# One hybrid transformer stack on one core: q, k and v projected from plain 32-bit operands, values for two units in one matmul, the out projection in the bank of oT

## The chip, the cores and the metric

The kernel runs on one core of one Trainium2 chip. The time is the device time of one execution in microseconds (us), the median of three runs where runs are compared. The engines are named as the profile names them: PE is TensorE (matmuls), PEld its weight loads, DVE is VectorE, ACT is ScalarE, POOL is GpSimd, SP issues the transfers.

## The reference

Two attention blocks (self attention with relative positions, then cross attention) over 32 sequences of 128 tokens by 128 features come first, the last term of the reference is a stack of six layers of local attention and a gated feed forward. The change is in those six layers:

```
def attn_layer(x, Wqkv, qs, ksc, Wo):
    qkv = x @ Wqkv                       # x (32, 128, 128), Wqkv (128, 3072)
    q, k, v = split(qkv) into 16 heads of 64
    q = l2norm(q) * qs
    k = l2norm(k) * ksc
    q, k = rotary with scale (q), 1/scale (k)
    out = local_attention(q, k, v)       # band of 32 tokens, softmax
    return out @ Wo                      # (1024, 128)
for i in range(6):
    x = attn_layer(shift_tokens(x), Wqkv[i], q_scale[i], k_scale[i], Wo[i]) + x
    x = ffn_layer(shift_tokens(x), ...) + x
```

All of it is 32-bit floating point.

## The kernel before

One program per engine, joined by semaphores. Part 1 (the first two attention blocks) runs over the 32 sequences. Then a hardware loop runs over the six layers; each layer is an attention stage and a feed forward stage. The stream lives in SBUF as `zS`, feature by token, one batch (sequence) after another.

The attention stage works in units of four heads of one batch: 4 units to a batch, 128 units to a layer. `pipeline` writes each engine's stream as a loop over k with `emit(k, i, on)`, eight units to a loop body; `on(d)` is the piece that works on the unit d steps back. One pass of k is called a step here. On PE a step is, in this order:

- q and k of unit k (`on(0)`), one bank of 512 columns, called **qk** below;
- four transposes of rotated q and k (`on(5)`, L972), **T1**;
- four score products (`on(6)`, L981), **S**;
- four products of v and transposed probabilities into `oT_ps` (`on(9)`, L990), **PV**;
- the value projection (`on(2)`), 256 columns, **v**;
- four transposes of the probabilities (`on(8)`, L1004), **T2**;
- in every fourth step the out projection of the batch just finished (`on(10)`, L1012), eight products, **WO**.

Projections use `split_product` (L456 to L458): an operand is held as a rounded part (type F32R) and a rest, and three F32R products are summed in PSUM. ACT writes the rounded part of the shifted batch (`xs_hi`, `round_batch`), POOL the rest (`xs_lo`, `round_rest`); POOL also splits Wqkv of the next layer in eight pieces during the feed forward stage (`split_wqkv`, L1379 and L1381), and that of layer 0 in part 1. The raw weights land in `own_crossed`, which is scratch of the attention stage. The score, PV, WO, mean and w2 products take plain 32-bit operands; the profile shows each of these as two MATMUL records.

ACT in a step: Ln and Exp for the norms (odd k), copy of T1's bank (`qkT`), copy of `oT_ps`, Square of q and k, copy of v to `v_sb`, four Exp of the softmax (L1061). DVE in a step: two rotary products (L1085, L1087), in one step of four the residual add of WO's result (L1094, `res`), the sum of squares (L1099), the reciprocal `ri` (L1102), four masked score copies with row maxima (L1108), the copy of T2's bank (L1115). POOL in a step: `rot` times norm (L1139), sum of the rotary halves (L1145), clamp (L1151), probabilities times `ri` (L1155).

`v_ps` and `y_ps` (WO's result) share bank 2, `oT_ps` is bank 3. A bank is not written by PE while another engine reads it, which sets two of the waits:

```
                if on(10) and (k - 10) % UB == UB - 1:
                    pe.wait_ge(L["oT"], n(10) + 1)
                    if on(2):
                        pe.wait_ge(L["v"], n(2) + 1)
```

Of the kernel before, what the change touches and what calls it, by code (L numbers as in the profile page):

```python
# [127 lines left out]
def build(nc, x, ctx_in, mask, w_qs, w_ks, w_vs, w_rel, emb_bias, pos_bias, w_out0, b_out0,  # L128
# [4 lines left out]
    with ctx:  # L133
# [730 lines left out]
        xs_hi = sb("xs_hi", [128, 2, T], F32R)  # L864
        xs_lo = sb("xs_lo", [128, 2, T], F32R)
        xs = (xs_hi, xs_lo)
# [39 lines left out]
        v_ps, y_ps = banks[2][:, 0:G * DL], banks[2][:, 256:256 + T]  # L906
        oT_ps = banks[3][:, 0:2 * T]
# [9 lines left out]
        def layer_loads(sp):  # L917
            def load_attention(l):

                if not isinstance(l, int):  # L920
# [654 lines left out]
```

## Time and profile before

| | |
|---|---|
| median of 3 runs | 4431.28 us (4424.67 to 4432.01) |
| the profiled execution | 4431.28 us, its span 4429.5 us |
| PE busy | 4092.6 us, 92% |
| DVE busy | 3591.9 us, 81% |
| ACT busy | 3076.9 us, 69% |
| POOL busy | 3008.9 us, 68% |
| mean granted PE clock | 0.976 |

Part 1 takes the first 767 us, each layer after it some 606 us, of which the attention stage is some 530 us. Busy time is counted per engine; matmuls overlap one another, so what a group of matmuls costs PE is read here from start to start in the timeline, and not from its busy time. The profiled execution is the median run.

### The profile page before, as it was taken

The numbers are of one execution on the slowest core, as the hardware profiler recorded it, in microseconds if no ns is written. First come the engines' busy times: TensorE is split into PE (matmuls) and PEld (weight loads), VectorE is DVE, ScalarE is ACT, GpSimd is POOL, SyncE is SP. The second block draws the span as 40 slices with busy tenths as digits, with TensorE's granted clock in tenths as the row PEclk, the third lists the DMA queues.
The fourth block names the chain that finished last, engine by engine and source line by source line (L and its number), as shares of the span: only waits on it lengthen the run. The fifth ranks groups of instructions, "written<-read, shape, count | busy, mean of one in ns | idle before, by whom it ended". The sixth has DMA issues, their size and how long they took to land.

```text
span 4429.5 us, 114498 instructions
## 1 busy us (share of the span) xinstructions
PE 4092.6 (92%) x32016; PEld 3272.5 (74%) x32016; DVE 3591.9 (81%) x12077; ACT 3076.9 (69%) x11581; POOL 3008.9 (68%) x3393
## 2 busy tenths in 40 slices
PE   7888887999999999989999999999899999999998
PEld 5777775777776777757777767777577777677775
DVE  5666674988878888869888788888688887888885
ACT  1554454888865888838888558888388885688883
POOL 2333332888865888838888568888288885688881
PEclk9999997999999999999999999999999999999998
DMA  4222221000000000000000000000000000000000
GB/s 142 78 83 85 78 77 50 1 0 0 0 20 7 0 0 0 0 26 1 0 0 0 20 7 0 0 0 0 26 1 0 0 0 20 7 0 0 0 0 20
DMA packets 75917, 82.97 MB, mean 19 GB/s; under 512 B 13622, under 2 KB 69396, under 8 KB 74836
## 3 DMA queue, kind: packets, MB, share of 16 engines
q1 hardware_dynamic: 75732, 80.87, 5.7%
q8 instruction: 71, 1.16, 0.1%
q14 instruction: 114, 0.93, 0.1%
HBM read 45.33 MB, written 35.52 MB: 18 GB/s over the span
## 4 chain that ended last, share of the span: by engine, by line
PE 57%; DVE 17%; ACT 14%; issue 9%; POOL 2%; DMA 1%; ACTq 0%; DVEq 0%; SPq 0%; POOLq 0%; PEldq 0%
PE bank L1012 9%; PE bank_pair L981 7%; PE bank L990 6%; PE bank L456 6%; PE bank L972 4%; PE bank L1004 4%; PE bank L458 4%; PE bank L457 4%; ACT sq L1051 4%; ACT p L1061 3%; DVE own_crossed L1085 3%; DVE own_crossed L1087 2%; DVE ss L1099 2%; DVE p L1108 2%; PE bank_pair L1196 2%
## 5 line engine op out<-in xcount | busy, mean ns | idle before, releaser
L1061 ACT ACTIVATE p<-p,mx 128x128 f32<-128x128 f32 x3072 | 1198.1, 404 | 14.3 <-DVE mx L1108 14.2
L1145 POOL TENSOR_TENSOR rot<-own_crossed 128x512 f32<-128x512 f32 x768 | 983.9, 1281 | 28.9 <-DVE own_crossed L1087 28.9
L1155 POOL TENSOR_TENSOR p<-p,ri 128x512 f32<-128x512 f32 x768 | 801.3, 1043 | 53.6 <-DVE ri L1102 53.6
L1139 POOL TENSOR_TENSOR rot<-rot,rn 128x512 f32<-128x512 f32 x768 | 803.9, 1047 | 0.0
L1108 DVE CUSTOM_DVE_ANT_0 p<-bank_pair,band_f 128x128 f32<-128x128 f32 x3072 | 694.7, 283 | 80.2 <-issue 75.3
L456 PE MATMUL bank<-wqkv_hi,xs_lo 128*128 128x512 f32 (+1 forms) x1536 | 670.4, 436 | 38.4 <-POOL xs_lo L1128 23.8
L1041 ACT ACTIVATE qkT<-bank 128x512 f32<-128x512 f32 x768 | 454.4, 592 | 328.1 <-PE bank L972 327.8
L1061 ACT ACTIVATION_READ_ACCUMULATOR p<-p,mx 128x1 f32 x3072 | 620.1, 202 | 0.0
L1115 DVE COPY pTl<-bank 128x512 f32<-128x512 f32 x768 | 531.1, 691 | 102.3 <-PE bank L1004 100.6
L981 PE MATMUL bank_pair<-qkT 64*128 64x128 f32 x6144 | 550.4, 298 | 3.6 <-DVE mx L1108 2.8
L1085 DVE TENSOR_TENSOR own_crossed<-bank,rot_tab 128x512 f32<-128x512 f32 x768 | 524.3, 683 | 11.2 <-ACT sq L1051 10.4
L1099 DVE TENSOR_REDUCE ss<-sq 128x8 f32<-128x512 f32 x768 | 521.1, 679 | 5.4
L458 PE MATMUL bank<-wqkv_hi,xs_hi 128*128 128x512 f32 (+1 forms) x1536 | 524.7, 342 | 0.0
L457 PE MATMUL bank<-wqkv_lo,xs_hi 128*128 128x512 f32 (+1 forms) x1536 | 524.2, 341 | 0.0
L1087 DVE TENSOR_TENSOR own_crossed<-bank,rot_x 128x512 f32<-128x512 f32 x768 | 523.3, 681 | 0.0
L990 PE MATMUL bank<-pTl,v_sb 128*64 128x128 f32 x6144 | 508.7, 287 | 4.7 <-DVE pTl L1115 4.7
L981 PEld LDWEIGHTS bank_pair<-qkT 64*128 64x128 f32 x6144 | 403.5, 187 | 136.9 <-issue 136.9
L1051 ACT ACTIVATE sq<-bank 128x512 f32<-128x512 f32 x768 | 457.5, 596 | 37.9 <-PE bank L458 37.7
L1004 PE MATMUL bank<-ident,p 128*128 128x128 f32 x3072 | 467.6, 275 | 16.8 <-DVE zS L1094 15.2
L1012 PE MATMUL bank<-oT,wo 128*128 128x128 f32 x3072 | 396.4, 283 | 91.7 <-ACT v_sb L1056 88.8
L1012 PEld LDWEIGHTS bank<-oT,wo 128*128 128x128 f32 x3072 | 365.3, 195 | 131.7 <-issue 121.0
L972 PE MATMUL bank<-ident,rot 128*128 128x128 f32 x3072 | 461.3, 272 | 0.1
(195 smaller groups left out, 7520.9 us busy)
## 6 DMA issues: line engine op xcount, KB each, us to landing
pos_scratch<-pos_sb SPq DMA_DIRECT2D x32, 1020.0 KB, 4.3
sc<-pos_scratch SPq DMA_DIRECT2D x32, 512.0 KB, 4.0
own_crossed<-in_L_ffn_Wqkv SPq DMA_DIRECT2D x6, 1536.0 KB, 6.6
ctx_sb<-in_ctx SPq DMA_DIRECT2D x32, 128.0 KB, 3.4
wo<-in_L_ffn_Wo SPq DMA_DIRECT2D x6, 512.0 KB, 7.2
mrow<-in_mask_BxS_fk SPq DMA_DIRECT2D x1, 2048.0 KB, 7.7
x_all<-in_x SPq DMA_DIRECT2D x4, 512.0 KB, 8.8
out<-res SPq DMA_DIRECT2D x8, 256.0 KB, 2.3
```

Source lines behind the costliest of these rows:

```text
L456: nc.tensor.matmul(out_ap, lhsT[1], rhs[0], start=True, stop=False)
L457: nc.tensor.matmul(out_ap, lhsT[0], rhs[1], start=False, stop=False)
L458: return nc.tensor.matmul(out_ap, lhsT[0], rhs[0], start=False, stop=True)
L981: last = nc.tensor.matmul(s_ps[:, h % 2, h // 2 * T:(h // 2 + 1) * T], qkT[r, j, h // 2, :], qkT[r, j, 2 + h // 2, :], start=True, stop=True)
L990: last = nc.tensor.matmul(oT_ps[rows, h // 2 * T:(h // 2 + 1) * T], v_sb[:, (k - 9) % 8, h, :], pTl[:, (k - 9) % 2, h, :], start=True, sto ...
L1012: last = nc.tensor.matmul(y_ps, wo[:, c, :], oT[:, slot, c % 2 * T:(c % 2 + 1) * T], start=(c == 0), stop=(c == OUT_CHUNKS - 1))
L1061: last = nc.scalar.activation(p[:, j, h, :], p[:, j, h, :], ACT.Exp, bias=mx[:, j, h:h + 1], scale=-1.0, accum_out=psums[:, j, h:h + 1])
L1085: nc.vector.tensor_tensor(own[:, j4, :, :].rearrange("p (a h) n -> p a h n", a=2), banks[j][:, :].rearrange("p (a h n) -> p a h n", a=2, h=G),
L1108: last = nc.vector.tensor_tensor_reduce(p[:, (k - 6) % 4, h, :], s_ps[:, h % 2, h // 2 * T:(h // 2 + 1) * T], band_f[:, :], -1.0, -3 * MAS ...
L1139: nc.gpsimd.tensor_tensor(rot[:, j4, :, :], rot[:, j4, :, :], rn[:, jr, (k - 4) % 2, :].unsqueeze(2).to_broadcast([128, 2 * G, DL]), ALU.m ...
L1145: nc.gpsimd.tensor_tensor(rot[:, j4, :, :], own[:, j4, :, :], crossed[:, j4, :, :], ALU.add).then_inc(L["rot0"], 1)
L1155: nc.gpsimd.tensor_tensor(p[:, j, :, :], p[:, j, :, :], ri[:, j, :].unsqueeze(2).to_broadcast([128, G, T]), ALU.mult).then_inc(L["pn"], 1)
```

## The change

Wqkv is loaded straight into one buffer `wqkv`, and no engine splits it. ACT copies the shifted batch into one plain buffer `xs`. q and k of a unit are one plain product, and v is one plain product of 512 columns for two units, in every odd step at `on(3)`. ACT copies v for two units at once. WO's result moves from bank 2 to bank 3, beside `oT_ps`; WO then waits for the copies of oT instead of the copy of v, and PV of the step after WO waits for the residual add. On DVE the wait for S moves ahead of the reciprocal.

```
-        wqkv_hi = sb("wqkv_hi", [128, 3, INNER], F32R)
-        wqkv_lo = sb("wqkv_lo", [128, 3, INNER], F32R)
+        wqkv = sb("wqkv", [128, 3, INNER])
...
-                if isinstance(first, int) and first + k < 4:
-                    if first + k == 0:
-                        wait_apart(pool, L["w_attn"], 16 * ATTN_LOADS)
-                    split_wqkv(pool, 0, 2 * (first + k))
-                    split_wqkv(pool, 0, 2 * (first + k) + 1)
...
-        v_ps, y_ps = banks[2][:, 0:G * DL], banks[2][:, 256:256 + T]
-        oT_ps = banks[3][:, 0:2 * T]
+        v_ps = banks[2]
+        oT_ps, y_ps = banks[3][:, 0:2 * T], banks[3][:, 2 * T:3 * T]
...
-                    split_product(banks[k % 2][:, :].rearrange("p (a n) -> p a n", a=2), [x[:, k // UB % 2, :] for x in xs],
-                                  [w[:, 0:2, g * G * DL:(g + 1) * G * DL] for w in wqkv]).then_inc(L["proj_qk"], 1)
+                    nc.tensor.matmul(banks[k % 2][:, :].rearrange("p (a n) -> p a n", a=2), xs[:, k // UB % 2, :],
+                                     wqkv[:, 0:2, g * G * DL:(g + 1) * G * DL], start=True, stop=True).then_inc(L["proj_qk"], 1)
...
-                    pe.wait_ge(L["v"], n(9) + 1)
+                    pe.wait_ge(L["v"], P + 4 * i + (k - 9) // 2 + 1)
                     if reused(first, k, 9, 1):
                         pe.wait_ge(L["oT"], n(9))
+                    if on(11) and (k - 11) % UB == UB - 1:
+                        pe.wait_ge(L["res"], NB + batch_of(i, k, 11) + 1)
...
-                if on(2):
-                    if reused(first, k, 2, 1):
-                        pe.wait_ge(L["v"], n(2))
-                    g = (k - 2) % UB
-                    split_product(v_ps, [x[:, (k - 2) // UB % 2, :] for x in xs], [w[:, 2, g * G * DL:(g + 1) * G * DL] for w in wqkv]).then_inc(L["proj"], 1)
+                if on(3) and k % 2 == 1:
+                    m = P + 4 * i + (k - 3) // 2
+                    if reused(first, k, 3, 2):
+                        pe.wait_ge(L["v"], m)
+                    g = (k - 3) % UB
+                    nc.tensor.matmul(v_ps[:, :], xs[:, (k - 3) // UB % 2, :], wqkv[:, 2, g * G * DL:(g + 2) * G * DL], start=True, stop=True).then_inc(L["proj"], 1)
...
                     pe.wait_ge(L["oT"], n(10) + 1)
-                    if on(2):
-                        pe.wait_ge(L["v"], n(2) + 1)
+                    if on(9):
+                        pe.wait_ge(L["oT"], n(9) + 1)
...
-                nc.scalar.activation(xs_hi[:, j, :], shifted(b, 1).rearrange("p a n -> p (a n)"), ACT.Copy).then_inc(L["xs_hi"], 1)
+                nc.scalar.activation(xs[:, j, :], shifted(b, 1).rearrange("p a n -> p (a n)"), ACT.Copy).then_inc(L["xs"], 1)
...
-                    nc.scalar.activation(v_sb[:, (k - 2) % 8, :, :].rearrange("p h n -> p (h n)"), v_ps, ACT.Copy).then_inc(L["v"], 1)
+                    nc.scalar.activation(v_sb[:, (k - 3) % 8:(k - 3) % 8 + 2, :, :].rearrange("p u h n -> p (u h n)"), v_ps[:, :], ACT.Copy).then_inc(L["v"], 1)
...
+                if on(6):
+                    if reused(first, k, 6, 4):
+                        dve.wait_ge(L["T2"], n(6) - 3)
+                    if on(7):
+                        dve.wait_ge(L["S"], n(6) + 1)
+                    else:
+                        wait_apart(dve, L["S"], n(6) + 1)
                 if on(7):
                     dve.wait_ge(L["exp"], n(7) + 1)
                     nc.vector.reciprocal(ri[:, (k - 7) % 4, :], psums[:, (k - 7) % 4, :]).then_inc(L["ri"], 1)
                 if on(6):
-                    if reused(first, k, 6, 4):
-                        dve.wait_ge(L["T2"], n(6) - 3)
-                    wait_apart(dve, L["S"], n(6) + 1)
...
-            def round_rest(b, j):
-                wait_apart(pool, L["xs_hi"], NB + b + 1)
-                nc.gpsimd.tensor_tensor(xs_lo[:, j, :], shifted(b, 1).rearrange("p a n -> p (a n)"), xs_hi[:, j, :].bitcast(F32), ALU.subtract).then_inc(L["xs"], 1)
...
-            nc.gpsimd.tensor_copy(hi, raw).then_inc(L["wqkv_hi"], 1)
-            pool.wait_ge(L["wqkv_hi"], l * QUADS + e + 1)
-            nc.gpsimd.tensor_tensor(lo, raw, hi.bitcast(F32), ALU.subtract).then_inc(L["wqkv_split"], 1)
```

On PE, in the loop body of the attention stage, the step with an out projection stands in a row like this, from PV to qk of the next step; first before (L990 is PV, L456 to L458 with 256 columns v, L1004 T2, L1012 WO, L456 to L458 with 512 columns qk):

```order
L990 MATMUL bank<-pTl,v_sb 64x128 [waits l_oT,l_v,l_pT]
L990 MATMUL bank<-pTl,v_sb 64x128 x3
L456 MATMUL bank<-wqkv_hi,xs_lo 128x256 [waits l_v]
L457 MATMUL bank<-wqkv_lo,xs_hi 128x256
L458 MATMUL bank<-wqkv_hi,xs_hi 128x256
L1004 MATMUL bank<-ident,p 128x128 [waits l_pT,l_pn]
L1004 MATMUL bank<-ident,p 128x128 x3
L1012 MATMUL bank<-oT,wo 128x128 [waits l_v,l_oT]
L1012 MATMUL bank<-oT,wo 128x128 x7
L963 REGISTER_ALU
L456 MATMUL bank<-wqkv_hi,xs_lo 128x512 [waits l_own_crossed]
```

and now (L980 is PV, L989 v, L995 T2, L1003 WO, L953 qk):

```order
L980 MATMUL bank<-pTl,v_sb 64x128 [waits l_oT,l_v]
L980 MATMUL bank<-pTl,v_sb 64x128 x3
L989 MATMUL bank<-wqkv,xs 128x512 [waits l_v]
L995 MATMUL bank<-ident,p 128x128 [waits l_pT,l_pn]
L995 MATMUL bank<-ident,p 128x128 x3
L1003 MATMUL bank<-oT,wo 128x128 [waits l_oT]
L1003 MATMUL bank<-oT,wo 128x128 x7
L951 REGISTER_ALU
L953 MATMUL bank<-wqkv,xs 128x512 [waits l_own_crossed]
```

Three value products have become one that is twice as wide and stands in every second step only, and WO's wait names oT alone. In the step after it the wait for the residual add stood between PV and v:

```order
L990 MATMUL bank<-pTl,v_sb 64x128 [waits l_oT,l_v,l_pT]
L990 MATMUL bank<-pTl,v_sb 64x128 x3
L993 ISA
L456 MATMUL bank<-wqkv_hi,xs_lo 128x256 [waits l_v,l_res]
L457 MATMUL bank<-wqkv_lo,xs_hi 128x256
L458 MATMUL bank<-wqkv_hi,xs_hi 128x256
L1004 MATMUL bank<-ident,p 128x128 [waits l_pT,l_pn]
```

and now it stands ahead of PV, in a step without v:

```order
L969 MATMUL bank_pair<-qkT 128x128 x3
L977 ISA [waits l_oT,l_v,l_pT]
L980 MATMUL bank<-pTl,v_sb 64x128 [waits l_res]
L980 MATMUL bank<-pTl,v_sb 64x128 x3
L995 MATMUL bank<-ident,p 128x128 [waits l_pT,l_pn]
```

The wait moved ahead by PV's four products. On DVE, in the step with the residual add, before (L1094 is the add, L1099 the sum of squares, L1102 the reciprocal, L1108 the masked scores):

```order
L1094 ISA [waits l_WO]
L1094 TENSOR_TENSOR zS<-bank,zS 64x128
L1094 ISA
L1094 TENSOR_TENSOR zS<-bank,zS 64x128
L1099 TENSOR_REDUCE ss<-sq 128x8
L1102 RECIPROCAL ri<-psums 128x4 [waits l_exp]
L1108 ISA p,mx<-bank_pair,band_f 128x128 [waits l_T2,l_S]
L1108 ISA mx 128x1
```

and now (L1084, L1089, L1099, L1102 in the same roles):

```order
L1084 ISA [waits l_WO]
L1084 TENSOR_TENSOR zS<-bank,zS 64x128
L1084 ISA
L1084 TENSOR_TENSOR zS<-bank,zS 64x128
L1089 TENSOR_REDUCE ss<-sq 128x8
L1099 RECIPROCAL ri<-psums 128x4 [waits l_exp,l_S,l_T2]
L1102 ISA p,mx<-bank_pair,band_f 128x128
L1102 ISA mx 128x1
```

The waits for S and T2 now hold the reciprocal too.

## Rows read from the trace of the kernel before

**Rows 1.** The page: span, busy time, share of the span, instructions.

```profile
span 4429.5 us, 114498 instructions
PE 4092.6 (92%) x32016; PEld 3272.5 (74%) x32016; DVE 3591.9 (81%) x12077; ACT 3076.9 (69%) x11581; POOL 3008.9 (68%) x3393
```

**Rows 2.** Windows in the second layer's attention: length, busy per engine, clock, DMA.

```profile
1500.00:1600.00 100.00, 97.08 (x858) 79.56 (x857) 89.22 (x340) 84.27 (x334) 85.45 (x95) 1.00 0.00 0
```

**Rows 3.** Line L1012 in 1390:1890, then waits of the run (total, times, longest).

```profile
L1012 PE MATMUL bank<-oT,wo x480: 275/275/377, 1416.3 to 1880.0; 128*128 128x128 f32 x160
...
PE bank L1012 <- ACT v_sb L1056: 88.8, 180, 0.7
```

**Rows 4.** Timeline of PE, steady attention: start, length, line, what; idle before.

```profile
1500.89 0.60 PE L1004 MATMUL bank<-ident,p 128*128 128x128 f32 x4
1501.25 0.48 PE L456 MATMUL bank<-wqkv_hi,xs_lo 128*128 128x512 f32 x1
...
1502.03 0.60 PE L972 MATMUL bank<-ident,rot 128*128 128x128 f32 x4
...
1503.20 0.66 PE L990 MATMUL bank<-pTl,v_sb 128*64 128x128 f32 x8
...
1503.79 0.39 PE L456 MATMUL bank<-wqkv_hi,xs_lo 128*128 128x256 f32 x1
1504.01 0.28 PE L457 MATMUL bank<-wqkv_lo,xs_hi 128*128 128x256 f32 x1
...
1504.24 0.60 PE L1004 MATMUL bank<-ident,p 128*128 128x128 f32 x4
...
1510.96 0.60 PE L1004 MATMUL bank<-ident,p 128*128 128x128 f32 x4
...
1512.03 2.02 PE L1012 MATMUL bank<-oT,wo 128*128 128x128 f32 x16 [0.47 <-ACT v_sb L1056]
...
1513.81 0.48 PE L456 MATMUL bank<-wqkv_hi,xs_lo 128*128 128x512 f32 x1
```

**Rows 5.** Timeline of PE at the end of the first layer's attention.

```profile
1271.23 2.05 PE L1012 MATMUL bank<-oT,wo 128*128 128x128 f32 x16 [0.69 <-ACT v_sb L1056]
1273.12 1.02 PE L1207 MATMUL bank<-zS,mean_w 128*128 128x512 f32 x2
1273.98 0.60 PE L972 MATMUL bank<-ident,rot 128*128 128x128 f32 x4
...
1275.75 0.66 PE L1004 MATMUL bank<-ident,p 128*128 128x128 f32 x4
1276.24 1.02 PE L1207 MATMUL bank<-zS,mean_w 128*128 128x512 f32 x2
1277.10 0.60 PE L972 MATMUL bank<-ident,rot 128*128 128x128 f32 x4
```

**Rows 6.** Timeline of the other engines in the stretch of rows 4.

```profile
1502.14 0.68 DVE L1085 TENSOR_TENSOR own_crossed<-bank,rot_tab 128x512 f32<-128x512 f32 x1
...
1505.49 0.68 DVE L1085 TENSOR_TENSOR own_crossed<-bank,rot_tab 128x512 f32<-128x512 f32 x1
...
1509.79 1.04 POOL L1155 TENSOR_TENSOR p<-p,ri 128x512 f32<-128x512 f32 x1
...
1510.74 0.38 ACT L1046 ACTIVATE oT<-bank 128x256 f32<-128x256 f32 x1
...
1514.20 0.59 DVE L1094 TENSOR_TENSOR zS<-bank,zS 64x128 f32 x2 [0.72 <-PE bank L1012]
```

**Rows 7.** Timeline at an attention stage's end (1290) and after its start (1378, 1989).

```profile
1290.65 0.66 PE L1004 MATMUL bank<-ident,p 128*128 128x128 f32 x4 [2.54 <-DVE zS L1094]
...
1378.36 0.29 DVE L1117 TENSOR_TENSOR rot_tab<-rot_base,qk_scl 128x128 f32<-128x128 f32 x1 [3.58 <-issue]
...
1989.08 0.63 PE L457 MATMUL bank<-wqkv_lo,xs_hi 128*128 128x512 f32 x1
...
1989.50 0.63 PE L458 MATMUL bank<-wqkv_hi,xs_hi 128*128 128x512 f32 x1
```

More of the change, by code:

```diff
@@ L863, in build @@
         rot_x = sb("rot_x", [128, 2 * G, DL])
-        xs_hi = sb("xs_hi", [128, 2, T], F32R)
-        xs_lo = sb("xs_lo", [128, 2, T], F32R)
-        xs = (xs_hi, xs_lo)
+        xs = sb("xs", [128, 2, T])
         sq = sb("sq", [128, 2, 2 * G, DL])
@@ L991, in emit @@
                     last.then_inc(L["PV"], 1)
-                if on(11) and (k - 11) % UB == UB - 1:
+                if on(11) and not on(9) and (k - 11) % UB == UB - 1:
                     pe.wait_ge(L["res"], NB + batch_of(i, k, 11) + 1)
-                if on(2):
-                    if reused(first, k, 2, 1):
-                        pe.wait_ge(L["v"], n(2))
-                    g = (k - 2) % UB
-                    split_product(v_ps, [x[:, (k - 2) // UB % 2, :] for x in xs], [w[:, 2, g * G * DL:(g + 1) * G * DL] for w in wqkv]).then_inc(L["proj"], 1)
+                if on(3) and k % 2 == 1:
[4 more added lines that the diff above has]
+                    nc.tensor.matmul(v_ps[:, :], xs[:, (k - 3) // UB % 2, :], wqkv[:, 2, g * G * DL:(g + 2) * G * DL], start=True, stop=True).then_inc(L["proj"], 1)
                 if on(8):
@@ L1051, in emit @@
                     nc.scalar.activation(sq[:, k % 2, :, :].rearrange("p h n -> p (h n)"), banks[k % 2][:, :], ACT.Square).then_inc(L["square"], 1)
-                if on(2):
-                    act.wait_ge(L["proj"], n(2) + 1)
-                    if reused(first, k, 2, 8):
-                        act.wait_ge(L["PV"], n(2) - 7)
-                    nc.scalar.activation(v_sb[:, (k - 2) % 8, :, :].rearrange("p h n -> p (h n)"), v_ps, ACT.Copy).then_inc(L["v"], 1)
+                if on(3) and k % 2 == 1:
+                    act.wait_ge(L["proj"], P + 4 * i + (k - 3) // 2 + 1)
+                    if reused(first, k, 3, 8):
+                        act.wait_ge(L["PV"], n(3) - 6)
+                    nc.scalar.activation(v_sb[:, (k - 3) % 8:(k - 3) % 8 + 2, :, :].rearrange("p u h n -> p (u h n)"), v_ps[:, :], ACT.Copy).then_inc(L["v"], 1)
                 if on(6):
@@ L1155, in emit @@
                     nc.gpsimd.tensor_tensor(p[:, j, :, :], p[:, j, :, :], ri[:, j, :].unsqueeze(2).to_broadcast([128, G, T]), ALU.mult).then_inc(L["pn"], 1)
-                if on(-2) and (k + 2) % UB == 0:
-                    round_rest(batch_of(i, k, -2), (k + 2) // UB % 2)
-            round_rest(0, 0)
-            pipeline(pool, UNITS, 8, SKEW, emit, peeled=2, peeled_last=1, beside=beside)
+            pipeline(pool, UNITS, 8, SKEW, emit, peeled=2, beside=beside)
         mean_ps, var_ps, yf_ps = banks[0], banks[1], banks[7]
@@ L1370, in ffn_vector, with ffn_pool @@
             return beside, rest
[L1372 to L1383 removed]
+        def ffn_pool(pool, l):
             Q = l * QUADS
@@ L1405, in emit @@
                     roots(first + k)
-                if has_next and on(3):
-                    if not reused(first, k, 3, 1):
-                        wait_apart(pool, L["w_attn"], 16 * ATTN_LOADS * (l + 2))
-                    split_wqkv(pool, l + 1, first + k - 3)
             def rest():
-                pipeline(pool, QUADS, 2, 3, emit, peeled=2, done=2)
+                pipeline(pool, QUADS, 2, 0, emit, peeled=2, done=2)
             return beside, rest
@@ L1544, in _ @@
             pool.wait_ge(part1_done, 4)
-            with pool.Fori(0, LAYERS - 1) as l:
-                ffn_start, ffn_rest = ffn_pool(pool, l, True)
+            with pool.Fori(0, LAYERS) as l:
+                ffn_start, ffn_rest = ffn_pool(pool, l)
                 attention_pool(pool, l, ffn_start)
                 ffn_rest()
-            ffn_start, ffn_rest = ffn_pool(pool, LAYERS - 1, False)
-            attention_pool(pool, LAYERS - 1, ffn_start)
-            ffn_rest()
 _INS = ["x", "ctx_2048", "mask_BxS2_fk1", "L0_attn_w_qs", "L0_attn_w_ks", "L0_attn_w_vs", "L0_attn_w_rel_pos_k",
```

28 lines of the change are left out of this document (9 added, 19 removed).

## The prediction

> **What bounds the kernel now.** I read the busy line of the page first: PE is at 92% of the span, DVE at 81%, ACT and POOL below 70% [rows 1]. Such shares average stages with different limits, so next came windows inside an attention stage. There PE is busy 97.08 of 100 us at full clock, DVE 89.22 [rows 2]. The six attention stages are most of the run, 530 us of each layer's 606, so the question is what one batch costs PE there.
>
> In 1390:1890 the out projection has 480 MATMUL records, 16 to a batch, so 30 batches, the first record at 1416.3 and the last at 1880.0 [rows 3]. Less 1.7 us for the last group's own length and divided by 29 that is 15.93 us per batch. The timeline gives its parts, from start to start, since matmuls overlap and their lengths do not add. A step without WO is 3.35 us (T2 at 1500.89 and again at 1504.24) [rows 4]. In the step with WO, T2 starts at 1510.96, WO at 1512.03 and the next qk at 1513.81, which is 1.07 and 1.78 us; T2 to qk is otherwise 0.36 [rows 4]. Four steps and WO are 4 x 3.35 + (1.07 - 0.36) + 1.78 = 15.89, so the parts explain the period. Only one wait stands among them: WO waits for ACT's copy of v, 180 times in the run, 88.8 us, 0.49 each [rows 3]. PE is the bound, and a change in its own work shows in the time one to one.
>
> **qk.** Three F32R products of 512 columns become one plain product. From T2's start through qk to T1's start is 1502.03 - 1500.89 = 1.14 us [rows 4]. The trace has a plain product of the same shape in the same place: at the end of a layer the mean of the feed forward (L1207, 128x128 weights, 512 columns) stands between T2 and T1. It takes 0.86 (1273.12 to 1273.98), and T2's start to T1's is 1277.10 - 1275.75 = 1.35 [rows 5]. The whole step with it, which is a step of the changed kernel without v, is 3.12 (1273.12 to 1276.24) [rows 5]; 3.35 - 0.45 + 0.21 gives 3.11, so the two readings agree. Each qk costs +0.21, and three in a batch follow T2: +0.63.
>
> The Trainium skill (FP8 and Floating Point Precision, TensorE Precision Notes) says true FP32 takes four passes through the array, against one for the reduced form. With the back-to-back gap of TensorE: Matmul & The Clock Gate (Wait — 56ns, not 53.3ns?), 215.7 ns at 512 columns, an estimate is 0.86 for a plain product, and the trace agrees with its 0.86.
>
> **v.** Four times three products of 256 columns become two plain products of 512. v took 0.45 (1503.79 to 1504.24) [rows 4], 1.80 per batch. Plain, it is 0.86 at least, twice 1.72. But the first of the three took 0.22 (1503.79 to 1504.01) and the other two 0.23 together [rows 4]: what follows PV pays 0.10 more. Whether a plain product does, no row shows, so it is 0.86 to 0.96; I take the middle, 0.91. That is 1.82, +0.02 (-0.08 to +0.12).
>
> **WO.** Its wait moves from the copy of v to that of oT. ACT starts the copy of oT at 1510.74 [rows 6]; T2 runs from 1510.96 and WO could start 0.49 later, as the plain product after T2 did at 1276.24 [rows 4, 5]. The copy of oT, 0.38 long, ends at 1511.12, before 1511.45. In the changed step v and T2 stand between PV and WO, 0.86 + 0.49, and cover that copy. So the wait goes. T2 to WO to qk to T1 was 1.07 + 1.78 + 0.78 = 3.63 here, 3.65 at the mean wait; now it is 0.49 + 1.89 (WO to a plain product, 1271.23 to 1273.12) + 0.86 = 3.24 [rows 4, 5], with -0.41 as result. If WO to qk stays at 1.78 it is -0.52.
>
> **Sum of a batch:** 0.63 + 0.02 - 0.41 = +0.24, at least 0.63 - 0.08 - 0.52 = +0.03, at most 0.63 + 0.12 - 0.41 = +0.34. Over the 180 batches [rows 3]: +43 us, between +5 and +61.
>
> **What must not wait.** The residual add now has to be done before PV of the step after WO: qk, T1 and S, 0.86 + 1.17 = 2.0 us (T1 to PV is 1502.03 to 1503.20), lie between, and DVE, which waited 0.72 for WO, starts the add 0.39 after qk's start (1513.81) and takes 0.59 [rows 4, 6]. Behind that wait would queue PV, T2 and so DVE's copy. I cost it at nothing in the steady part; without the cover each batch would pay the delay. The reciprocal now waits for S, in the step with the add some 0.5 us; its reader, POOL's product, feeds T2 a step later, and POOL loses xs_lo and the wait for it. In the row POOL ends that product at 1510.83, 0.13 before T2 starts [rows 4, 6], so POOL was nearly a bound and gets looser. ACT's copy of v is two units at once: fewer instructions, in odd steps only, when PE's step is long too. The products on POOL in part 1 and in the feed forward, and the load, lie beside PE work: nothing.
>
> **Layer ends.** At the end T2 waited 2.54 us for the add, with PV ahead of the wait [rows 7]. PV is now behind it: +0.59 (PV to what follows, 1503.20 to 1503.79) [rows 4], 3.5 us in six layers, 0 at least. At the start the clock is at its lower level: a 512-column pass takes 0.42 (1989.08 to 1989.50) [rows 7], so three are 1.28 and four 1.7. DVE sets much of that stretch; I take +0.8 a layer, 5 us, with 0 and 12 as ends. xs comes 0.5 us earlier without POOL, but DVE starts its table only at 1378.36, after 3.58 us that no engine caused [rows 7], and the first unit waits there: nothing, at most -3. Together +8 (-3 to +15).
>
> The profiled run took 4431.28 us, 1.8 more than its span, and is itself the median. **4431 + 43 + 8 = 4482 us**, bounds 4433 and 4507.
>
> **Rivals.** *Handovers (faster).* T2 takes 0.36 before an F32R product and 0.49 before a plain one, WO 1.78 and 1.89. If these differences come from the stage's end and not from plain operands, three qk cost 3 x 0.08 = 0.24, the WO step is 0.36 + 1.78 + 0.86 = 3.00, -0.65, and v -0.08: -0.49 a batch, -88 us, 4431 - 88 + 8 = 4351. It decides once more than 0.29 us of handover a batch goes. Against it: no idle time is shown in those rows. Chance 0.06.
>
> *Streams alone.* If what F32R products took beyond their streams was waiting that plain ones pay too, a unit costs more by the streams' difference only. The later passes of v take 0.115 each [rows 4], one of 512 columns then 0.23: 0.86 - 0.69 for qk, 0.43 - 0.345 for v, 4 x 0.255 = 1.02, less 0.60 for WO's wait (1.07 - 0.49, at the mean wait) = +0.42 a batch, +76 and 8: 4515. For it: the 0.10 behind PV. Chance 0.12. With the gaps that the Trainium skill gives in TensorE: Matmul & The Clock Gate (Wait — 56ns, not 53.3ns?), N/2.4 + 2.5 ns, qk would cost 0.216 more and v 0.104, an estimate of +0.68 a batch or 4561; the trace's 0.45 for v, against 0.33 by that rule, speaks against it.
>
> *A new wait.* DVE runs its unit in 3.35 (1502.14 to 1505.49) [rows 6], and a step without v is 3.12. If PE had to wait for this 0.23 in both short steps of a batch: +0.46, +83 us, 4565. Against it: the steps with v take 4.03, the one with WO over 5.8, and DVE catches up there, as it does now in front of WO's result. Chance 0.10.
>
> *Nothing moves.* The lower bound holds everywhere, v at 0.86 and WO to qk at 1.78: 4431 + 5 + 0 = 4436. Chance 0.08. The forecast has 0.64, its own range 4450 to 4507.
>
> **Numbers.** 4480. The range 4440 to 4520 takes in the forecast and the streams (4515), leaves out the new wait and the handovers and most of no change. Differences under 0.2%, 9 us, are about what cannot be told from none. Faster is the handovers and a rest: 0.07; the same 0.07; slower 0.86.
>
> **What the new profile would show.** L953 from start to T1's start at 0.86; T2 to T1 at 1.35; steps of 3.12 and 3.98 to 4.08 in turn; no wait before the out projection; 16.1 to 16.3 us a batch. Wrong would be the forecast if T2 to the next product is 0.36 with plain operands (handovers), or if PE has idle time ahead of S, T1 or PV (a new wait).

## The result, and the profile after

The changed kernel takes 4465.32 us (4460.75 to 4470.49, four runs), the kernel before 4429.9 (4424.67 to 4432.01, four runs): a ratio of 1.0082, 95% interval 1.0065 to 1.01, so 35 us slower. The prediction was 4480, its range 4440 to 4520. The profiled execution took 4463.71 us; its span is 32.3 us above that of before [rows 1].

The page of the changed kernel: span, busy time (count), then the chain that ended last, and from the costliest groups PV's row with the idle time ahead of it.

```profile
span 4461.8 us, 108501 instructions
...
PE 4221.1 (95%) x29712; PEld 2961.0 (66%) x29712; DVE 3583.5 (80%) x12077; ACT 3096.0 (69%) x11197; POOL 2878.4 (65%) x3105
...
PE 87%; DVE 5%; ACT 4%; issue 3%; POOL 1%; DMA 0%; DVEq 0%; SPq 0%; ACTq 0%; POOLq 0%; PEldq 0%
...
L980 PE MATMUL bank<-pTl,v_sb 128*64 128x128 f32 x6144 | 512.1, 288 | 24.6 <-DVE zS L1084 19.9
```

PE has 2304 matmul records fewer and is 128 us busier, with fewer and longer products. The window that answers to [rows 2] (length, busy time of PE, PEld, DVE, ACT, POOL, clock, DMA) shows PE without any idle time in the steady part:

```profile
1500.00:1600.00 100.00, 100.00 (x780) 68.88 (x779) 89.00 (x337) 84.34 (x319) 84.49 (x88) 1.00 0.00 0
```

PE's timeline in the steady part, which answers to [rows 4] (L953 is qk, L960 T1, L969 S, L980 PV, L989 v, L995 T2, L1003 WO):

```profile
1500.83 0.66 PE L995 MATMUL bank<-ident,p 128*128 128x128 f32 x4
1501.32 1.02 PE L953 MATMUL bank<-wqkv,xs 128*128 128x512 f32 x2
1502.18 0.60 PE L960 MATMUL bank<-ident,rot 128*128 128x128 f32 x4
...
1503.95 1.13 PE L989 MATMUL bank<-wqkv,xs 128*128 128x512 f32 x2
1504.91 0.60 PE L995 MATMUL bank<-ident,p 128*128 128x128 f32 x4
1505.35 1.02 PE L953 MATMUL bank<-wqkv,xs 128*128 128x512 f32 x2
...
1508.46 1.02 PE L953 MATMUL bank<-wqkv,xs 128*128 128x512 f32 x2
...
1512.05 0.60 PE L995 MATMUL bank<-ident,p 128*128 128x128 f32 x4
1512.48 1.95 PE L1003 MATMUL bank<-oT,wo 128*128 128x128 f32 x16
1514.27 1.02 PE L953 MATMUL bank<-wqkv,xs 128*128 128x512 f32 x2
...
1528.55 1.61 PE L1003 MATMUL bank<-oT,wo 128*128 128x128 f32 x13
```

Read from start to start, qk takes 0.86 (1501.32 to 1502.18), a step without v 3.11 (1505.35 to 1508.46), v 0.96 and the T2 behind it 0.44 (1503.95, 1504.91, 1505.35). T2 to WO is 0.43 without idle time, WO to qk 1.79, and a batch 16.07 (1512.48 to 1528.55). Over the first 28 batches of this layer the mean is 16.066; in before it is 15.951, where batches of 15.93 and 15.97 take turns. A steady batch costs 0.115 more.

Not all of the loss is there. At a layer's end (L1209 spreads the roots of the feed forward's norm, L1202 is its variance) the timeline of the changed kernel reads:

```profile
1896.06 2.02 PE L1003 MATMUL bank<-oT,wo 128*128 128x128 f32 x16 [0.35 <-ACT oT L1036]
1897.92 0.60 PE L1209 MATMUL bank<-ident,rstd_rep 128*128 128x128 f32 x4
1901.64 1.00 PE L980 MATMUL bank<-pTl,v_sb 128*64 128x128 f32 x8 [3.12 <-DVE zS L1084]
1902.57 1.12 PE L995 MATMUL bank<-ident,p 128*128 128x128 f32 x4
1903.48 1.71 PE L1202 MATMUL bank<-mean_w,xsq 128*128 128x1 f32 x8
...
1909.67 3.17 PE L1003 MATMUL bank<-oT,wo 128*128 128x128 f32 x16 [0.48 <-ACT oT L1036]
1913.72 0.63 PE L1209 MATMUL bank<-ident,rstd_rep 128*128 128x128 f32 x4 [0.87 <-DVE zS L1084]
```

and its windows (length, PE's busy time, granted clock, DMA):

```profile
1895.00:1898.00 3.00, 2.65 (x25) 1.00 0.02 5
1902.00:1909.00 7.00, 6.22 (x39) 0.50 0.01 2
1914.00:1917.00 3.00, 3.00 (x18) 1.00 1.01 324
```

T2 takes 1.12 instead of 0.66, WO 3.17 instead of 1.95: behind the idle 3.12 us the granted clock is 0.50, which is 1.2 GHz instead of 2.4. In before the same layer keeps its clock:

```profile
1893.90 0.60 PE L1222 MATMUL bank<-ident,rstd_rep 128*128 128x128 f32 x4
...
1898.12 0.95 PE L1215 MATMUL bank<-mean_w,xsq 128*128 128x1 f32 x8
...
1902.23 2.05 PE L1012 MATMUL bank<-oT,wo 128*128 128x128 f32 x16 [0.48 <-ACT oT L1046]
1905.15 0.63 PE L1222 MATMUL bank<-ident,rstd_rep 128*128 128x128 f32 x4 [0.87 <-DVE zS L1094]
```

From one spreading of the roots to the next it is 15.80 us now and was 11.25 before. In the other five layers of before the clock fell too, 3.7 to 6.2 us behind the first spreading (now 3.2 to 4.2), and the stretch took 13.6 to 15.3 us. Its mean over the six layers was 13.95. Now it is 15.8 in five layers and 16.5 in one, so all six pay what some paid before.

The clock also fell a second time in four layers, 8 to 9 us behind the second spreading, inside the feed forward. The windows show it for the third layer, first in the changed kernel and then in the kernel before, in the same part of the feed forward:

```profile
2536.00:2541.00 5.00, 5.00 (x17) 0.66 0.00 0
2522.00:2527.00 5.00, 4.79 (x25) 1.00 0.00 0
```

Where the clock fell there, the way from the second spreading to the next layer's start took 75.5 to 75.8 us, and 73.8 to 74.6 where it did not. This holds in all thirteen traces of this case. In before it was one layer of five, now it is four of five. Without such a fall that way is some 0.3 us shorter with plain operands (73.9 in e3, e4 and e8, 74.2 in before and e2).

**The account of the 32.3 us of span.**

- Steady batches: 28 x 6 x 0.115 = 19.3.
- The stretch between the spreadings: 6 x (15.92 - 13.95) = 11.8.
- The two batches ahead of it, shorter since they have less left to project: 15.28 and 13.91 before, 15.45 and 14.66 now, 5.5 in six layers. WO to the first spreading, 1.79 before and 1.86 now, adds 0.4.
- The feed forward to the next layer's start: 74.6 before and 75.3 now in the mean of five, 3.4.
- A layer's start to its first WO: 41.4 before and 41.1 now in five layers, 40.4 and 38.7 in the first, -3.0.
- Part 1: it ended at 763.7 instead of 768.8, -5.1.

The terms add up to 32.3.

### The profile page after: what moved, and what is told of

It is laid out like the page before. It is cut to its first block, busy times and chain, and to the rows that moved or that the text cites. A ratio compares the mean times of both kernels' runs of the same rounds, so it can differ in the third digit from the quotient of the medians.

```text
span 4461.8 us, 108501 instructions
## 1 busy us (share of the span) xinstructions
PE 4221.1 (95%) x29712; PEld 2961.0 (66%) x29712; DVE 3583.5 (80%) x12077; ACT 3096.0 (69%) x11197; POOL 2878.4 (65%) x3105
## 3 DMA queue, kind: packets, MB, share of 16 engines
q8 instruction: 66, 1.08, 0.1%
## 4 chain that ended last, share of the span: by engine, by line
PE 87%; DVE 5%; ACT 4%; issue 3%; POOL 1%; DMA 0%; DVEq 0%; SPq 0%; ACTq 0%; POOLq 0%; PEldq 0%
PE bank L953 14%; PE bank_pair L969 11%; PE bank L980 10%; PE bank L989 9%; PE bank L995 9%; PE bank L1003 8%; PE bank L960 7%; PE bank_pair L1183 3%; PE bank_pair L556 1%; PE bank L452 1%; PE bank L550 1%; PE bank L454 1%; PE bank L453 1%; PE bank L532 1%; ACT sc L622 1%
## 5 line engine op out<-in xcount | busy, mean ns | idle before, releaser
L953 PE MATMUL bank<-wqkv,xs 128*128 128x512 f32 x1536 | 803.8, 607 | 26.9 <-DVE own_crossed L1077 14.4
L1102 DVE CUSTOM_DVE_ANT_0 p<-bank_pair,band_f 128x128 f32<-128x128 f32 x3072 | 692.4, 282 | 6.1
L960 PEld LDWEIGHTS bank<-ident,rot 128*128 128x128 f32 x3072 | 382.7, 141 | 399.9 <-issue 399.9
L1051 ACT ACTIVATION_READ_ACCUMULATOR p<-p,mx 128x1 f32 x3072 | 585.4, 191 | 0.0
L969 PE MATMUL bank_pair<-qkT 64*128 64x128 f32 x6144 | 549.4, 297 | 3.5 <-DVE mx L1102 3.5
L980 PE MATMUL bank<-pTl,v_sb 128*64 128x128 f32 x6144 | 512.1, 288 | 24.6 <-DVE zS L1084 19.9
L995 PEld LDWEIGHTS bank<-ident,p 128*128 128x128 f32 x3072 | 355.4, 142 | 263.1 <-issue 262.4
L1089 DVE TENSOR_REDUCE ss<-sq 128x8 f32<-128x512 f32 x768 | 521.0, 678 | 5.4
L969 PEld LDWEIGHTS bank_pair<-qkT 64*128 64x128 f32 x6144 | 402.6, 186 | 136.1 <-issue 136.1
L995 PE MATMUL bank<-ident,p 128*128 128x128 f32 x3072 | 489.1, 282 | 0.0
L1036 ACT ACTIVATE oT<-bank 128x256 f32<-128x256 f32 x768 | 292.3, 381 | 247.8 <-PE bank L980 247.1
L960 PE MATMUL bank<-ident,rot 128*128 128x128 f32 x3072 | 461.4, 273 | 1.4
L989 PE MATMUL bank<-wqkv,xs 128*128 128x512 f32 x768 | 435.4, 649 | 0.0
```

The source lines that it names most:

```text
L953: nc.tensor.matmul(banks[k % 2][:, :].rearrange("p (a n) -> p a n", a=2), xs[:, k // UB % 2, :], wqkv[:, 0:2, g * G * DL:(g + 1) * G * DL] ...
L960: last = nc.tensor.transpose(qkT_ps[:, c * T:(c + 1) * T], rot[:, (k - 5) % 4, 2 * c:2 * c + 2, :].rearrange("p h n -> p (h n)"), ident[:, :])
L969: last = nc.tensor.matmul(s_ps[:, h % 2, h // 2 * T:(h // 2 + 1) * T], qkT[r, j, h // 2, :], qkT[r, j, 2 + h // 2, :], start=True, stop=True)
L980: last = nc.tensor.matmul(oT_ps[rows, h // 2 * T:(h // 2 + 1) * T], v_sb[:, (k - 9) % 8, h, :], pTl[:, (k - 9) % 2, h, :], start=True, sto ...
L989: nc.tensor.matmul(v_ps[:, :], xs[:, (k - 3) // UB % 2, :], wqkv[:, 2, g * G * DL:(g + 2) * G * DL], start=True, stop=True).then_inc(L["pr ...
L995: last = nc.tensor.transpose(pT_ps[:, h * T:(h + 1) * T], p[:, (k - 8) % 4, h, :], ident[:, :])
```

## The experiments

Two theories stood first. **A**: in the steady part PE's own work is the whole bound, that is its products and the handovers from one group of products to the next; the plain operands cost time, and the new place of WO takes some of it back. **B** (rival): the loss is in new waits, of the reordered DVE or of PV behind the residual add. The kernel before, run beside the experiments, took 4426.8 to 4429.7 us.

**e1, only WO's place.** The kernel before with WO's result beside `oT_ps`, its operands and its v as they were. PV of the step after WO waits for the residual add here too.

```
-        v_ps, y_ps = banks[2][:, 0:G * DL], banks[2][:, 256:256 + T]
-        oT_ps = banks[3][:, 0:2 * T]
+        v_ps = banks[2][:, 0:G * DL]
+        oT_ps, y_ps = banks[3][:, 0:2 * T], banks[3][:, 2 * T:3 * T]
...
-                    if on(2):
-                        pe.wait_ge(L["v"], n(2) + 1)
+                    if on(9):
+                        pe.wait_ge(L["oT"], n(9) + 1)
```

> The kernel before with one part of the change alone: WO's result moved to the bank of oT, its wait on the copies of oT, PV's wait for the residual add. Operands stay split, v stays one unit at a time. Theory A (PE's own work is the bound, and the wait for the copy of v was a pure loss): a batch goes from 15.93 to 15.35 us (the 0.49 of idle and 0.1 of restart go), 180 times, so about 104 us less, some 4326 us, and PE shows no idle time before WO. Theory B (PE is only one of several nearly full engines; POOL's product ends 0.13 before T2 needs it, and that chain hangs on the rounding of the batch by ACT and POOL): the wait comes back in front of T2, a batch loses 0.1 to 0.3 only, 4375 to 4410 us.

Measured: 4317.75 us (4312.14 to 4318.4), ratio 0.9744 [0.9728, 0.9761], 112 us faster; A said 4326. Its timeline at WO (L1014; L1006 is T2, L456 qk):

```profile
1500.04 0.60 PE L1006 MATMUL bank<-ident,p 128*128 128x128 f32 x4
1500.48 1.95 PE L1014 MATMUL bank<-oT,wo 128*128 128x128 f32 x16
1502.18 0.48 PE L456 MATMUL bank<-wqkv_hi,xs_lo 128*128 128x512 f32 x1
...
1515.68 1.95 PE L1014 MATMUL bank<-oT,wo 128*128 128x128 f32 x16
```

A batch is 15.22 in the mean (15.20 in these rows). T2 to WO fell from 1.07 to 0.44 and WO to qk from 1.78 to 1.70: the wait showed 0.49 us on average, and its removal is worth 0.73 a batch, 123 us in the steady batches. The layers' ends took 12 us of that back: the stretch between the spreadings is 15.6 to 16.5 us in all six layers, as in the changed kernel, though q, k and v are still split here. So the loss at the ends comes with WO's place, and not with the plain operands.

**e2, operands split again.** The changed kernel with all else as it is (v for two units, WO beside oT, DVE's new order).

```
-                    nc.tensor.matmul(v_ps[:, :], xs[:, (k - 3) // UB % 2, :], wqkv[:, 2, g * G * DL:(g + 2) * G * DL], start=True, stop=True).then_inc(L["proj"], 1)
+                    split_product(v_ps[:, :], [x[:, (k - 3) // UB % 2, :] for x in xs], [w[:, 2, g * G * DL:(g + 2) * G * DL] for w in wqkv]).then_inc(L["proj"], 1)
```

> The changed kernel with only the operands undone: q, k and v from rounded part and rest as before, but v for two units in one group of three products, WO beside oT, the wait on DVE as changed. Theory A (PE's work decides; plain operands cost it 0.21 for each qk, and a handover of 0.1 follows PV once for each group of v): v is 0.10 + 3 x 0.233 = 0.80 for two units against 0.90 before, so a batch is 15.93 - 0.58 - 0.20 = 15.15 us, some 140 us less than before, 4290 us. Theory B (POOL and the rounding chain become the bound): between 4340 and 4410 us, with PE idle ahead of T2 or T1. A third one, that plain operands as such are not what costs, would leave it near the changed kernel, 4465.

Measured: 4305.12 us (4300.07 to 4306.39), ratio 0.9717 [0.9701, 0.9733]. A holds: a batch is 15.15, as it said, and the time is 15 us above its number, most of it at the layers' ends (15.8 to 15.9 between the spreadings). So the parts add up: WO's place -112, v for two units -13, plain operands +160. The change lost by its operands nearly one and a half times what WO's place gave.

**e3, WO waits for v too.** The old wait, in the changed kernel.

```
+                    if on(3):
+                        pe.wait_ge(L["v"], P + 4 * i + (k - 3) // 2 + 1)
```

> The changed kernel, with one wait added: WO waits for the copy of v of its own step too, as it did before. Theory A: ACT can start that copy only after v, oT's copy and the square, and takes 0.6, so it ends 0.4 to 0.5 us after WO could start; that is +70 to +110 us, 4535 to 4575 us. If the move of WO saved nothing (other work would have filled the time), no change, 4465.

Measured: 4556.48 us (4555.25 to 4557.65), ratio 1.0286 [1.0269, 1.0303], 91 us above the changed kernel. The row of waits (total, times, longest) and its timeline:

```profile
PE bank L1005 <- ACT v_sb L1048: 53.3, 180, 0.3
```

```profile
1515.69 0.60 PE L995 MATMUL bank<-ident,p 128*128 128x128 f32 x4
1516.63 2.02 PE L1005 MATMUL bank<-oT,wo 128*128 128x128 f32 x16 [0.34 <-ACT v_sb L1048]
1518.49 1.02 PE L953 MATMUL bank<-wqkv,xs 128*128 128x512 f32 x2
```

The row shows 53 us of idle time, the cost is 91. T2 to WO is 0.94 against 0.43, WO to qk 1.86 against 1.79: 0.58 for a wait shown as 0.34. The rest lies in starts that no longer overlap what stands ahead of them: T2 is 0.60 long by the profile, without a wait WO starts 0.17 before its end, and with the wait it starts 0.34 behind it. A's range, 4535 to 4575, holds.

**e4, DVE's old order.** In the changed kernel the reciprocal goes ahead of the wait for S again.

```
+                if on(7):
+                    dve.wait_ge(L["exp"], n(7) + 1)
+                    nc.vector.reciprocal(ri[:, (k - 7) % 4, :], psums[:, (k - 7) % 4, :]).then_inc(L["ri"], 1)
                 if on(6):
                     if reused(first, k, 6, 4):
                         dve.wait_ge(L["T2"], n(6) - 3)
-                    if on(7):
-                        dve.wait_ge(L["S"], n(6) + 1)
-                    else:
-                        wait_apart(dve, L["S"], n(6) + 1)
+                    wait_apart(dve, L["S"], n(6) + 1)
```

> The changed kernel with the order of before on DVE alone: the reciprocal before the wait for the scores. Theory A (PE is the bound, with no wait of its own on this chain): the same time, 4465 us within 5. Rival (part of the loss comes from the reciprocal held back by the wait for S, which delays POOL's product and T2): 10 to 30 us less.

Measured: 4466.14 us (4464.43 to 4468.51), ratio 1.0085 [1.0068, 1.0101]. No difference, so B loses its DVE half. Its other half, PV behind the residual add, is in e1 too, where a steady batch got shorter by more than the wait that went.

**e6, v's product twice.** In the changed kernel the product of L989 is issued two times into the same place.

```
+                    nc.tensor.matmul(v_ps[:, :], xs[:, (k - 3) // UB % 2, :], wqkv[:, 2, g * G * DL:(g + 2) * G * DL], start=True, stop=True)
```

> The changed kernel (4465 us) with v's product issued twice, the second over the first: one more plain product of 512 columns in each second step, 192 batches in all, two in each; the output is the same. Theory A: TensorE's own work is the bound in the steady part, and the next of the same kind takes what plain products take beside each other, 0.86 us: 2 x 0.86 x 192 = 330 us, so 4780 to 4810 us, no new idle time of TensorE. Theory B: there is slack behind TensorE's products that the trace does not show (its waits are hidden in the modelled ends of the products): less than half of it shows, 4465 to 4630 us.

Measured: 4780.95 us (4779.69 to 4782.16), ratio 1.08 [1.0782, 1.0818], +316 us. Added work shows whole: the batch is 17.79, 1.72 above 16.07, twice 0.86. There is no slack behind PE's products for a wait to hide in, and what is added beside a plain product costs 0.86, not the 0.96 behind PV.

**e7, v alone plain.** e2 with v as a plain product of the rounded parts; the rests of v's operands are left out.

```
+                    nc.tensor.matmul(v_ps[:, :], xs[0][:, (k - 3) // UB % 2, :].bitcast(F32), wqkv[0][:, 2, g * G * DL:(g + 2) * G * DL].bitcast(F32), start=True, stop=True).then_inc(L["proj"], 1)
```

> The kernel with split operands (4305 us), v alone plain: v's product takes the rounded part of both operands as plain 32-bit values and leaves the rests out; q and k stay split. Theory A: the costs of the plain products add up one by one. By the traces a step with v is 4.03 - 3.11 = 0.92 us longer with a plain v, and 3.68 - 2.98 = 0.70 us with a split one, so 0.22 twice in a batch, 192 batches: +84 us, 4380 to 4398 us; the other 76 us of the 160 between the two kernels are q and k. Theory B: a plain product beside split ones pays a change of kind at both of its ends or saves it (v stands between PV and T2, never beside q and k): then v alone is worth less than 40 or more than 130 us.

Measured: 4351.48 us (4349.39 to 4355.05), ratio 0.9831 [0.9815, 0.9848]: 46 us above e2, where A expected 84 and B under 40 or over 130. Neither range was met. Its timeline (L1001 is v, L1007 T2, L456 to L458 qk) shows a step of 2.96 without v and 3.85 with it:

```profile
1511.22 0.48 PE L456 MATMUL bank<-wqkv_hi,xs_lo 128*128 128x512 f32 x1
...
1514.18 0.47 PE L456 MATMUL bank<-wqkv_hi,xs_lo 128*128 128x512 f32 x1
...
1516.72 1.13 PE L1001 MATMUL bank<-wqkv_hi,xs_hi 128*128 128x512 f32 x2
1517.68 0.60 PE L1007 MATMUL bank<-ident,p 128*128 128x128 f32 x4
1518.03 0.48 PE L456 MATMUL bank<-wqkv_hi,xs_lo 128*128 128x512 f32 x1
```

e2 is not a clean base for this: some of its steps without v take 3.01 instead of 2.96, since T2 starts late, and in e7 and e5 they do not. So the steady part of e7 is compared with e5.

**e5, the input rounded a step earlier.** e2 with one edit on ACT:

```
-                if on(-2) and (k + 2) % UB == 0:
-                    if reused(first, k, -2, 2 * UB):
-                        act.wait_ge(L["proj"], P + 4 * i + (k + 2) // 2 - 2)
-                    round_batch(batch_of(i, k, -2), (k + 2) // UB % 2)
+                if on(-3) and (k + 3) % UB == 0:
+                    if reused(first, k, -3, 2 * UB):
+                        act.wait_ge(L["proj"], P + 4 * i + (k + 3) // 2 - 2)
+                    round_batch(batch_of(i, k, -3), (k + 3) // UB % 2)
```

> The kernel with split operands, v for two units and WO beside oT (4305 us), with one edit: ScalarE rounds the next batch's input one step earlier, GpSimd's subtraction for the rest stays in its step. In the trace of that kernel some T2 waited 0.3 us for GpSimd's product p, 20 of them in a stretch of 300 us (4.9 us, so some 1.6% of the time). Theory A: GpSimd is late there because its subtraction waits for ScalarE's rounding of the same step, and these waits go with the edit: 20 per 300 us over some 2900 us of steady batches is 47 us, of which a half or more comes back, 4260 to 4285 us. Theory B: GpSimd is late by its own work, not by the wait for the rounding: no change, 4298 to 4312 us, the waits of T2 stay.

Measured: 4287.62 us (4285.52 to 4288.73), ratio 0.9685 [0.9669, 0.9701], 17.5 us below e2, just above A's range of 4260 to 4285. Two rows of e2's waits in 1400:1700:

```profile
POOL xs_lo L1135 <- ACT xs_hi L1025: 24.6, 19, 1.3
...
PEld bank L1007 <- POOL p L1162: 4.9, 20, 0.3
```

In e5 neither POOL's wait for the rounding nor T2's for POOL stands among the waits of that stretch, so A's mechanism is there, but it is only half of the gain: the steady batches gave 8.5 us (15.10 against 15.15 a batch). Another 11 us came at the layers' starts, which the expectation did not have: with the input rounded earlier, the way from a layer's start to its first WO is shorter, 235.5 us in the sum of six layers against 246.5. Ends and feed forwards went both ways with the clock.

The steps of e5 are 2.96 and 3.68. Against these, e7's plain v costs 3.85 - 3.68 = 0.17. Over whole batches it is 15.42 - 15.10 = 0.32, 0.16 for each v and 54 us in 168 steady batches; the other 10 us between the two kernels (4351.48 - 4287.62 = 64) are mostly e5's shorter starts. The rest of a batch, 16.07 - 15.42 = 0.65, is q and k, 0.16 a unit: 0.65 x 168 = 109 us of the 114 measured between e7 and the changed kernel.

**e8, PE kept at work in the wait at the layer's end.** The changed kernel with transpositions of the unit matrix, read by nobody, ahead of the last PV that waits for the residual add; theory A here is that idle time lets the clock fall.

```
                     if on(11) and (k - 11) % UB == UB - 1:
+                        if not on(6):
+                            pe.wait_ge(L["mx"], U + UNITS)
+                            for _ in range(22):
+                                nc.tensor.transpose(s_ps[:, 0, 0:T], ident[:, :], ident[:, :])
                         pe.wait_ge(L["res"], NB + batch_of(i, k, 11) + 1)
```

> The changed kernel (4465 us) with 22 transpositions of the unit matrix, used by nobody, into S's bank at each layer's end, ahead of the PV that waits 3.12 us for the residual addition; they end about when that wait ends (22 x 0.13 = 2.9 us). In its trace TensorE ran at a granted clock of 0.50 behind this wait, the stretch from one spreading of the roots to the next (1897.92 to 1913.72 in one layer) took 15.8 us, and in the kernel before the same stretch took 11.25 us in the one layer where the clock stayed at 1.00, 13.6 to 15.3 in the others. Theory A: the idle wait is what lets the clock fall, and at the full clock the stretch takes some 12 us: 4 us less in each of 6 layers, 4437 to 4446 us. Theory B: the clock falls there whatever TensorE does in that wait, by its little work after it: 4462 to 4468 us, the clock still 0.50.

Measured: 4442.61 us (4439.22 to 4447.15), ratio 1.0034 [1.0022, 1.0046], 23 us below the changed kernel. Its layer's end and windows:

```profile
1893.46 0.60 PE L1213 MATMUL bank<-ident,rstd_rep 128*128 128x128 f32 x4
1893.89 2.56 PE L980 MATMUL bank_pair<-ident 128*128 128x128 f32 x22
1897.18 0.66 PE L984 MATMUL bank<-pTl,v_sb 128*64 128x128 f32 x8 [0.72 <-DVE zS L1088]
...
1902.72 2.05 PE L1007 MATMUL bank<-oT,wo 128*128 128x128 f32 x16 [0.48 <-ACT oT L1040]
1905.64 0.63 PE L1213 MATMUL bank<-ident,rstd_rep 128*128 128x128 f32 x4 [0.87 <-DVE zS L1088]
```

```profile
1897.00:1904.00 7.00, 5.21 (x51) 1.00 0.01 2
```

The stretch is 12.2 instead of 15.8 in five layers of six, and in one, where the clock fell later, 14.66. That is 20 us in the sum of six. The falls of the clock inside the feed forward stayed, in four layers of five.

**e11, the same in the kernel before.** Twenty such transpositions between PV and the wait.

```
+                    if on(9) and not on(6):
+                        pe.wait_ge(L["mx"], U + UNITS)
+                        for _ in range(20):
+                            nc.tensor.transpose(s_ps[:, 0, 0:T], ident[:, :], ident[:, :])
                     pe.wait_ge(L["res"], NB + batch_of(i, k, 11) + 1)
```

> The kernel before (4428 to 4431 us) with 20 of the same transpositions at each layer's end, between PV and the wait of 2.54 us for the residual addition, so that both kernels can be compared without the fall of the clock. In the trace of before the stretch from one spreading of the roots to the next took 13.74, 11.25, 14.68, 15.25, 13.57 and 15.22 us, 11.25 where the clock stayed up. Theory A: the clock fell behind this wait here too, and all six now take some 11.3 us: 83.7 - 67.8 = 16 us less, 4410 to 4416 us, which leaves the changed kernel with its own 22 transpositions (4442.6) some 30 us behind. Theory B: the clock's fall belongs to the changed kernel and its plain operands: 4425 to 4431 us.

Measured: 4415.93 us (4408.06 to 4417.32), ratio 0.9965 [0.9951, 0.9979]. The stretch is 11.26 in five layers and 12.59 in one. With PE kept at work on both sides the changed kernel stands 26.7 us behind (4442.61 - 4415.93) instead of 35: some 9 us of the loss were the clock. By the traces 5 of them lie between the spreadings (11.8 us of difference without transpositions, 6.7 with them) and some 3 in the feed forward, where both kernels now have falls, in four and in three layers of five. These last are not shown to come from the change. At the full clock the stretch is still 12.2 against 11.26, 0.9 a layer more with PV behind the wait.

**e9 and e10, the fastest with transpositions.** e9 is e5 with e8's edit. e10 has 20 more at the layer's start:

```
+                    if k == 2 and not reused(first, k, 0, 3):
+                        for _ in range(20):
+                            nc.tensor.transpose(s_ps[:, 0, 0:T], ident[:, :], ident[:, :])
                     if reused(first, k, 0, 2):
                         pe.wait_ge(L["own_crossed"], n(0) - 1)
```

> The fastest so far (4287.6 us: split operands, v for two units, WO beside oT, the input rounded a step earlier) with the same 22 transpositions. Theory A: 4260 to 4270 us. Theory B: 4285 to 4290 us.

> As the one before, and 20 more such transpositions at each layer's start, behind the second q and k product, where TensorE waits for the first unit's own and crossed (2.76 us in the changed kernel's trace, the products around it at a clock of 0.50). Theory A: the clock stays at 1.00 there too; the products of the first units take half of 3 to 4 us less each: 2 to 4 us less per layer, 12 to 24 us below the one before. Theory B: VectorE's rotation of the first unit sets the time there, and TensorE's clock is worth nothing: within 3 us of the one before.

Measured: e9 4267.38 us (4262.85 to 4273.58), ratio 0.9641 [0.9625, 0.9658]; e10 4270.67 (4264.64 to 4275.06), 0.9641 [0.9625, 0.9657]. At the start the products of the first units do run at the full length again in e10 (0.39 a pass behind the transpositions, 0.63 in e9), and the time stays: a layer's start to its first WO takes 234.9 us in the sum of six layers, against 235.6 in e9. The clock costs nothing there; PE still waits for DVE's rotated products between its own. e9 beats both kernels, by 3.6% the one before.

## Why the prediction was right, and where a term was off

**Sign, bound and mechanism held.** PE's own work is the bound (e6: added work shows whole), the loss is the operands (e2: +160) less WO's wait (e1: -112), and neither DVE's order (e4) nor the residual add in the steady part cost anything: the add runs from 1514.58 to 1515.17 in the changed kernel, PV starts at 1516.31. Of the signs that were named, the step with v (4.03) came out inside its bounds and the batch, 16.07, just below its 16.1 to 16.3.

**qk.** T2's start to T1's was read as 1.35 from the feed forward's mean; it is 1.35 (1500.83 to 1502.18) where PV stands ahead of T2, and the step 3.11 for 3.12. A plain product of the same shape, in the same place, was the right row. Where a plain v stands ahead of T2 it is 1.30 (1504.91 to 1506.21), once in a batch: -0.05.

**v.** The middle, 0.91, was a choice between 0.86 and 0.96. v measured 0.96, the upper end: +0.10 in a batch for two. The T2 behind it then takes 0.44 instead of 0.49, which gives half of this back; it is counted with qk and WO here.

**WO.** "T2 to WO ... now it is 0.49 + 1.89 (WO to a plain product, 1271.23 to 1273.12)" is the term that was mis-sized: it is 0.43 + 1.79. The 1.89 was read behind a WO that had waited 0.69 [rows 5], and a WO that waits keeps the product behind it back as well: with the wait taken away WO to an F32R product fell from 1.78 to 1.70 (e1), with the wait put back WO to a plain one rose from 1.79 to 1.86 (e3). A duration read behind a wait that the change removes is too long. That is -0.16 a batch. The period of before was taken 0.02 too short, since its 29 periods held one of the shorter last batches (15.28). Together -0.05, +0.10, -0.16 and -0.02 turn +0.24, within rounding, into the measured +0.115, and +43 us over all batches into +19.

**Layer ends and starts.** +8 was taken, -3 to +15; the ends cost some 17 and the starts gave 3. The step "PV is now behind it: +0.59" priced only the instruction moved behind the wait; at the full clock e8 and e11 differ by 0.9 a layer. The wait grew from 2.54 to 3.12 with it, and what followed ran at half the clock in all layers. The trace of before showed such a fall already, below the row that was read in its first layer [rows 7]:

```profile
1292.68 1.11 PE L1004 MATMUL bank<-ident,p 128*128 128x128 f32 x4
...
1296.18 3.62 PE L1012 MATMUL bank<-oT,wo 128*128 128x128 f32 x16 [0.48 <-ACT oT L1046]
```

The Trainium skill (TensorE: Matmul & The Clock Gate, HAM oscillation — how this bites in real kernels) names gaps in TensorE's work, there while it waits for a transfer, as what throws it back to the lower clock. e8 and e11 agree for a wait on another engine, with 3.6 us back in a layer of e8. That the longer wait is what made it all six layers is not shown: e5 has PV behind the wait too, and three of its layers took 14.4 to 14.5 us.

The two last short batches together grew from 29.19 to 30.11 us. e1 has 29.40 and e2 29.60, so 0.2 a layer came with WO's place, 0.2 with v for two units and 0.5 with the plain operands. The prediction took these batches as steady ones, at +0.24 each.

**Part 1.** Priced at nothing, 5 us shorter in the profiled execution (763.7 against 768.8). But e1 and e2, which still split the weights on POOL there, end it at 764.4 and 765.2, and e11, whose part 1 is that of before, at 765.4. So most of it is a difference between executions, and not the change.

**The rivals.** "Handovers (faster)" fell by T2 to qk at 0.49, the new wait by PE's 100.00 busy of 100. "Nothing moves", with WO to qk at 1.78, had one of its two conditions right. "Streams alone" asked for +0.42 a batch, and +0.115 was measured. That the 4465 lie in the forecast's own range, 4450 to 4507, is part luck: the batches were taken 24 us too dear, the ends and starts 7 too cheap, and part 1 (-5) and the feed forward (+3) were priced at nothing.

## What to carry to other kernels

Three summed F32R products cost less than one plain product here (0.16 us less per 512 columns). With PE as the bound the plain operands lost 160 us; whether they pay where an engine that splits them is the bound, no run here shows. Read a handover in a place where nothing had waited: an idle time shown as 0.3 to 0.5 us cost 0.6 to 0.7, since the overlap with the group ahead is lost with it (e3, e1). And where TensorE waits some 3 us in a chain that ends last, look at the granted clock of what follows; unread transpositions in the wait gave back 2 to 4 us a layer here.

## What the runs showed of the hardware that was not expected

- A wait's cost against its row: 53.3 us shown, 91 paid (e3); 88.8 shown in before, 123 gained in the steady batches (e1).
- Transpositions to what follows, start to start: 0.49 to a plain product when PV stands ahead of them, 0.44 when a plain v does, 0.35 to an F32R product behind a plain v (e7) and 0.41 behind PV (e7, 1513.77 to 1514.18). So what stands ahead of the transpositions counts for some 0.05, and what follows them for some 0.08.
- The clock's fall at the layer's end differs from layer to layer in one execution of before: the same stretch took 11.25 to 15.25 us, and even with transpositions one layer in six took 12.59 (e11) or 14.66 (e8), and two took 13.35 (e10). What decides it among layers stays open.
- A fall of the clock inside the feed forward, 8 to 9 us behind the second spreading, costs some 1.6 us. It came in no layer of e2 and in four of five in the changed kernel, e5, e8 and e10; what brings it stays open.
- At the layer's start the lower clock cost nothing (e10).
